# The last chunk of a feed-forward product in split half precision instead of fp32

**Profile.** One profiled execution on the slowest core, in us unless ns is written; L12 is line 12 of the kernel. 1 busy time (PEld: TensorE's weight loads), 2 busy tenths in 40 slices (PEclk: granted clock), 3 DMA queues, 4 the chain that ended last, 5 costly groups with the idle time before them and its releaser, 6 DMA issues.

```text
span 1427.8 us, 24659 instructions
## 1 busy us (share of the span) xinstructions
PE 1330.3 (93%) x7700; PEld 769.9 (54%) x7700; DVE 1150.4 (81%) x2295; ACT 923.0 (65%) x1717; POOL 314.5 (22%) x390
## 2 busy tenths in 40 slices
PE   4899999989999999998989999999998869999996
PEld 2577766754445454544444445454544336767764
DVE  7789999887778787778876778787878777888875
ACT  6676776465666766665865666766666876776741
POOL 2254454360101000310030101000310003444433
PEclk8999999999999999999999999999999999999998
DMA  6165554440010000102010010000102212555544
GB/s 178 35 157 141 138 153 123 123 119 0 31 45 16 29 30 0 46 0 90 30 45 1 30 45 16 29 30 1 45 1 91 72 36 60 144 137 140 128 107 118
DMA packets 91449, 98.43 MB, mean 69 GB/s; under 512 B 9035, under 2 KB 87380, under 8 KB 91348
## 3 DMA queue, kind: packets, MB, share of 16 engines
q1 hardware_dynamic: 86884, 80.91, 19.0%
q0 software_dynamic: 4464, 16.25, 6.0%
HBM read 55.43 MB, written 25.46 MB: 57 GB/s over the span
## 4 chain that ended last, share of the span: by engine, by line
PE 72%; DVE 14%; ACT 6%; issue 4%; DMA 0%; DVEq 0%; POOL 0%; ACTq 0%; SPq 0%; POOLq 0%
PE PS L1756 64%; PE PS L1882 3%; DVE R L1164 2%; DVE R L1158 2%; PE PS L1764 2%; DVE run_max L1152 2%; PE PS L1853 2%; ACT R L1596 2%; ACT R L1600 1%; DVE x_st L878 1%; ACT R L1555 1%; DVE R L849 1%; DVE R L959 1%; PE PS L1862 1%; DVE st L783 1%
## 5 line engine op out<-in xcount | busy, mean ns | idle before, releaser
L1756 PE MATMUL PS<-R 128*128 128x512 f16 (+3 forms) x3456 | 722.4, 364 | 37.0 <-DVE R L1164 27.6
L1756 PEld LDWEIGHTS PS<-R 128*128 128x128 f16 (+1 forms) x3456 | 327.5, 98 | 398.6 <-DVE R L1164 54.2
L1164 DVE TENSOR_TENSOR R<-R 128x512 f16<-128x512 f32 (+3 forms) x288 | 188.9, 656 | 99.4 <-ACT R L1600 97.6
L1587 ACT ACTIVATE R<-PS 128x512 f32 (+5 forms) x288 | 160.1, 557 | 160.5 <-PE PS L1756 160.4
L1596 ACT ACTIVATE R<-R 128x512 f32<-128x512 f32 (+4 forms) x288 | 169.6, 589 | 57.3 <-DVE R L1158 56.5
L1756 PE MATMUL PS<-R,w_hi 128*128 128x512 f16 x636 | 193.1, 386 | 9.4 <-DVE R L833 8.6
L1152 DVE TENSOR_TENSOR run_max<-run_max,R 128x512 f32<-128x512 f32 (+3 forms) x272 | 182.7, 672 | 8.4 <-DVE run_max L1152 1.7
L1756 PE MATMUL PS<-w_hi,R 128*128 128x256 f16 x1024 | 187.7, 273 | 1.5 <-DVE R L913 1.5
L1600 ACT ACTIVATE R<-R 128x512 f16<-128x512 f32 (+3 forms) x288 | 171.1, 594 | 26.7 <-ACT R L1596 0.4
L1158 DVE TENSOR_TENSOR R<-R,max_row 128x512 f32<-128x512 f32 (+4 forms) x288 | 187.0, 649 | 0.5 <-ACT max_row L1664 0.5
L1756 PE MATMUL PS<-w_lo,R 128*128 128x256 f16 x512 | 139.6, 273 | 0.0
(11 more groups left out here) (129 smaller groups left out, 1687.9 us busy)
## 6 DMA issues: line engine op xcount, KB each, us to landing
R<-x_scratch SPq DMA_DIRECT2D x48, 512.0 KB, 4.3
x_scratch<-R SPq DMA_DIRECT2D x32, 512.0 KB, 3.1
R<-R POOLq DMA_DIRECT2D x31, 512.0 KB, 4.6
R<-oh_scratch SPq DMA_DIRECT2D x32, 320.0 KB
R<-in_L_attn_x SPq DMA_DIRECT2D x16, 512.0 KB, 5.2
R<-oh_scratch SPq DMA_DIRECT2D x32, 256.0 KB
out<-R SPq DMA_DIRECT2D x16, 512.0 KB, 3.1
R<-in_L_ffn_W SPq DMA_DIRECT2D x2, 288.0 KB
```

The lines of the kernel that those rows point to most:

```text
L1164: v.tensor_tensor(p_lo[:, i * TT + lo:(i + 1) * TT], pf[:, (i % 2) * TT + lo:(i % 2 + 1) * TT], p_hi[:, i * TT + lo:(i + 1) * TT], ALU.sub ...
L1587: a.activation(cols(ring, ring_m + i * TT + lo, TT - lo), ps_s[:, i, lo:], ACT.Abs, scale=1.0 / (QS * XS * D ** 0.5)).then_inc(abs_done, 1)
L1756: ins = t_.matmul(dst, w, xx, start=start and n == 0, stop=stop and n == last, skip_group_check=skip)
```

**Old kernel.**

| | us |
|---|---|
| median of 3 runs | 1434.1 (1433.8 to 1434.25) |
| the profiled execution's own time | 1429.62 |
| its span in the trace | 1427.8 |
| TensorE busy | 1330.3 (93% of the span) |
| VectorE busy | 1150.4 (81%) |
| ScalarE busy | 923.0 (65%) |
| GpSimd busy | 314.5 (22%) |
| second feed-forward stage | about 1150 to 1427.8 |

**Task.**

```python
x_mixed = _mix(x, mix_kernel)                                    # three neighbouring rows
h = jnp.einsum('bsd,pdm->bspm', x_mixed, W1) + b1                # 9 paths of 64
stacked_paths = jnp.einsum('bspm,pmd->bspd', h, W2) + b2
scores = jnp.tanh(x_mixed @ Wo1 + bo1) @ Wo2 + bo2
weights = jax.nn.one_hot(jnp.argmax(scores, axis=-1), 9)         # one path per row
collapsed = jnp.einsum('bspd,bsp->bsd', stacked_paths, weights)
return _layernorm(x + collapsed, gamma, beta)

x = x + 0.5 * ffn(_layernorm(x))
x = x + attn(_layernorm(x))
x = x + 0.5 * ffn(_layernorm(x))
```

**Change tried.** In the second feed-forward stage chunk 4 takes the split form too: `whole` is true in the first stage only. `masked_high` and `masked_low` then run for the third group of each tile as well, in the turns where the program already has the call, and in two new calls for tile 0. The count of finished groups follows the new number of groups per tile. The fp16 halves of this part of W2 and the room for the halves of the chunk are there before the change.

```diff
         def whole(ph, c):
 
-            return c == LAST
+            return ph == 0 and c == LAST
 
         def groups_before(ph, t):
 
-            return use(ph, t) * (len(GROUPS) - 1)
+            whole_tiles = min(use(ph, t), NTT)
+            return whole_tiles * (len(GROUPS) - 1) + (use(ph, t) - whole_tiles) * len(GROUPS)
...
                     masked(0, 4)
                     mixed_low(ph, 2)
                     masked_low(0, 1)
+                    masked_low(0, 2)
                     input_moments(5)
...
                 masked_high(0, 0)
                 x_high(ph, 2)
                 masked_high(0, 1)
+                if ph == 1:
+                    masked_high(0, 2)
                 transposed(ph, 4)
```

**Outcome.** Run time stayed within half a per cent, down by 0.27%.

| | before | after |
|---|---|---|
| median of 11 runs, us | 1434.11 (1432.54 to 1435.5) | 1430.06 (1428.27 to 1432.51) |
| ratio, with its 95% interval | | 0.9973 (0.9964 to 0.9981) |
| the profiled execution's own time, us | 1429.62 | 1430.06 |
| span in the trace, us | 1427.8 | 1428.1 |
| VectorE busy, us | 1150.4 | 1159.4 |

The changed kernel is 4.05 us faster by the medians and 3.9 us by the ratio. So the traces are compared stretch by stretch.

The account below looks back on a forecast made before the run. The prediction took TensorE to bound the second feed-forward stage's steady turns: 13 x 0.42 = 5.5 us saved, less 1.2 us in the last turns, is 4.3 us, so 1434.1 - 4.3 = 1429.8 us, range 1427.3 to 1431.6 us.

Parts of the forecast that it names:

- The price of TensorE's matmuls: Second feed-forward stage, chunk 4: 12 split matmuls of 256 columns take 1.31 us against 1.73 in fp32, saving 0.42 a tile.
- The passes fit into the other engines' waiting: Steady turns: new passes, 0.52 us on ScalarE and 0.61 on VectorE, fit into idle times of 2.76 and 1.12 us.
- the prologue: Start of the second feed-forward stage: should not move, as VectorE waits there for TensorE afterwards.
- The last two turns give 1.2 us back: Last turns: VectorE's low pass stands right ahead of the sum without idle time, so each gives 0.61 us back.
- What TensorE saves in its last tiles: Last tiles of the second feed-forward stage: TensorE's saving there is not on the chain of waits.
- The slower case: VectorE has no room, the late sum delays the next product: 16 x 0.61 = 9.8 us added, 1443.9 us; slower: chance 0.04.

**Why the prediction was right, but for one detail.**

The forecast was 1429.8 us, 4.3 below before; measured are 1430.06 us, 4.05 below by the medians, 3.9 by the ratio of 0.9973 (0.9964 to 0.9981).

**The main cause.** TensorE sets the pace of the second feed-forward stage. The last chunk of a tile's product (chunk 4) costs it 1.73 us as an fp32 product and 1.30 us as 12 fp16 matmuls, and the steady turn falls from 15.55 to 15.13 us. With the split product alone, and without the passes on ScalarE and VectorE that make its fp16 halves, the turn is the same 15.13 us. Thirteen tiles at 0.42 us, less 1.2 us that VectorE's new pass costs in the last turns, come to 4.3 us; the traces show 4.22.

**The price of TensorE's matmuls** was right: a saving of 0.42 us a tile was worked out from the pace of the other split matmuls, and 0.42 was measured. The Trainium skill, "TensorE: Matmul & The Clock Gate", section "Wait — 56ns, not 53.3ns?", gives N / 2.4 GHz + 2.5 ns between matmuls at full clock, an estimate of 109 ns for 256 columns and 1.31 us for 12; the trace agrees, with 1.30.

**The passes fit into the other engines' waiting** was right in the steady turns. VectorE's new pass was sized at 0.61 us, half of a pass over twice the columns; 0.60 was measured, in part by luck. The record of one pass is longer than half (0.69 us), but the pass starts before the end of the one in front of it, and only 0.60 us are added. ScalarE's was sized at 0.52 us and its record shows 0.63; it falls into the 2.76 us that ScalarE waited there, and 1.69 and 0.44 us of waiting remain around it. With the passes alone, beside the fp32 product, the steady turn stayed at 15.55 us and VectorE's wait before it adds the product to the rows (the sum) fell from 1.12 to 0.52 us. That 0.60 and 0.42 would just fit into 1.12 was right, with 0.10 us left, but it was no limit: with one more pass of 0.60 us the turn still was 15.13 us. The sum then came 0.4 us later against TensorE, whose first matmul into the freed banks still followed its end by 0.30 us (0.68 us in the changed kernel). In the prologue the passes cost nothing, as forecast: where no half clock held it up, it took 25.7 us against 26.1 before, which is the 0.4 us saved on tile 0.

**The last two turns give 1.2 us back** was right. The sum of tile 13 and that of tile 14 follow the low pass, which writes the fp16 rest, directly there. With fp32 kept for tiles 14 and 15, and also with all tiles split and only the new low passes of these two moved behind the sum, the stretch from the first sum to the last is 214.48 us instead of 215.69: 1.21 us. What TensorE saves in its last tiles is off the path, as forecast: with the split product and no passes, the last three distances between sums are those of before (13.80, 12.75 and 8.08 us).

**One detail was passed over.** Tiles 11 and 12 were counted among the steady turns, with their wait of 1.12 us. Before, VectorE waited only 0.54 us ahead of these sums, so a pass of 0.60 and a gain of 0.42 do not fit:

```profile
1367.25 1.22 DVE L913 SCALAR_TENSOR_TENSOR R<-PS,R 128x1024 f32<-128x1024 f32 x1 [0.54 <-PE PS L1882]
```

The distance from the sum of tile 10 to that of tile 11 is 14.65 us, against 14.26 with the split product and no passes, so the sum of tile 11 comes 0.39 us late. That this cost nothing in the end was not foreseen. With fp32 kept for tiles 14 and 15 the sum of tile 11 was late by the same 0.39 us, the distance from tile 12 to 13 was 0.40 us shorter (13.40 against 13.80), and the whole stretch was 214.48 us, the same as with no passes at all. In the changed kernel 0.42 us for tile 0, and 3.80 from the first sum to the last, are 4.22 us, where 4.3 were forecast.

**The slower case**, in which VectorE has no room and 9.8 us are added, did not come. Both passes beside the old product cost 0.11% (0.01 to 0.2%), 1.2 us in the trace.

**What stays open.** In five of the six traces of kernels with some part of the change TensorE ran its first products of this stage partly at half clock; from the first mask of tile 0 to the first sum they took 28.5 to 29.0 us, against 26.1 in both traces of before and 25.7 in the one without it. The kernel with the split product alone had it too, and there it was over at 1188 us, before anything of the change had run (1199.25 us). The one without it (fp32 in the last two tiles) is the changed kernel's code up to there; its half clock fell earlier (0.70 between 1174 and 1177 us), where TensorE has long waits for other engines, as in the second trace of before, and cost nothing. So the half clock needs nothing of the change, and the change does not always bring it. Whether the passes make it more frequent, and so take part of the gain, two traces of before can't tell; it may account for the scatter of a few us between runs. The Trainium skill, "TensorE: Matmul & The Clock Gate", section "What's actually happening", says that the clock gate's phase is not tied to the start of the kernel, so that the same kernel has more or fewer slow matmuls from run to run. By that rule this is chance of the launch; that equal code gave 25.7 and 28.5 us here agrees with it, but doesn't show it.

**What to carry to other kernels.**

Where TensorE runs without a gap, as in these steady turns, a saving on it was worth its full time per turn, and the new work on the other engines cost nothing as long as it fitted into their waits. These can be read from the idle time ahead of the step that TensorE needs next; that idle time is a careful bound, as TensorE may need the step only somewhat later. Read the last turns by themselves: there TensorE has less to do, the same idle time is gone, and here work put ahead of the step that everything waits for was paid in full. In such a turn, put work that is not needed soon behind that step; here this alone was worth 1.2 us in the trace.

**What the runs showed of the hardware.**

An fp32 matmul of 128x128 by 256 columns took 0.43 us (1.73 us for 4), and the three fp16 matmuls that replace it 0.33 us (1.30 us for 12): here the split form was a quarter cheaper on TensorE than fp32. The Trainium skill, "FP8 and Floating Point Precision", section "TensorE Precision Notes", counts four passes for true fp32, and three fp16 matmuls against four passes agree with this ratio.

A short VectorE instruction on fp32 in SBUF shows 689 ns in the trace at 512 columns, but adds 0.60 us to a busy queue. The Trainium skill, "VectorE: DVE Perf Modes", section "The TRN2 errata — SBUF-src ops pay a fixed extra latency per instruction", has (N + 151) / 0.96 ns for an fp32 addition of two tensors, an estimate of 691 ns; this subtraction's single duration agrees, while a sum over a busy engine goes by the 0.60.

Small GpSimd operations grew though nothing of theirs was changed. In the steady turns this one of 4 columns took 0.23 us before and 0.69 us after: first the timeline of before, then that of the changed kernel:

```profile
1275.20 0.23 POOL L596 TENSOR_SCALAR neg<-mv 128x4 f32<-128x4 f32 x1
```

```profile
1278.07 0.74 DVE L819 SCALAR_TENSOR_TENSOR R<-R,kmix 128x512 f32<-128x512 f32 x1
1278.21 0.69 POOL L597 TENSOR_SCALAR neg<-mv 128x4 f32<-128x4 f32 x1
```

It now falls into a VectorE instruction with two inputs in SBUF, and ends about when that does, at 1278.90 against 1278.81 us. The Trainium skill, "SBUF — State Buffer", section "SBUF: two separate sides", tells of a port pair that GpSimd and VectorE can only hold in turn, among others when VectorE has two inputs in SBUF; the trace agrees with it. It cost nothing here: only GpSimd's own next step waited for it, and the steady turn is still the time of TensorE's matmuls.
